# Attention and gated FFN on one core: v product moved to its own body, unread matmuls taken out, two group buffers

**Profile.** One profiled execution on the slowest core, in us unless ns is written; L12 is line 12 of the kernel. 1 busy time (PEld: TensorE's weight loads), 2 busy tenths in 40 slices (PEclk: granted clock), 3 DMA queues, 4 the chain that ended last, 5 costly groups with the idle time before them and its releaser, 6 DMA issues. The chain is left out here.

```text
span 1496.3 us, 25443 instructions
## 1 busy us (share of the span) xinstructions
PE 1391.3 (93%) x7474; PEld 705.6 (47%) x7474; DVE 1103.9 (74%) x1903; ACT 999.7 (67%) x1670; POOL 498.1 (33%) x633
## 2 busy tenths in 40 slices
PE   7989999999999999999999999999999999999775
PEld 4444444544445454444445454444545444444453
DVE  4868778787968788687878878696878878684431
ACT  0555678677677777777677777767777767767331
POOL 2102224233433423333433423343342333332223
PEclk9999999999999999999999999999999999999988
DMA  5030312112120312112030211212031211200000
GB/s 133 13 58 15 57 18 48 26 40 37 34 37 14 60 18 48 30 36 38 13 57 15 57 22 41 34 33 36 14 60 18 50 28 30 40 19 12 11 0 15
DMA packets 54325, 51.17 MB, mean 34 GB/s; under 512 B 10232, under 2 KB 36216, under 8 KB 54264
## 3 DMA queue, kind: packets, MB, share of 16 engines
q1 hardware_dynamic: 54272, 50.50, 17.8%
HBM read 11.61 MB, written 4.19 MB: 11 GB/s over the span
## 5 line engine op out<-in xcount | busy, mean ns | idle before, releaser
L825 DVE TENSOR_REDUCE maxes<-s_ps 128x2 f32<-128x1024 f32 x506 | 615.3, 1216 | 250.6 <-PE s_ps L539 249.8
L675 ACT ACTIVATE probs<-sT_ps 128x512 f32<-128x512 f32 x1024 | 556.9, 599 | 299.5 <-PE sT_ps L520 297.6
L520 PE MATMUL sT_ps<-q_rows,k_rows 26*128 26x512 f32 x1024 | 278.0, 499 | 12.6 <-ACT probs L675 9.4
L552 PE MATMUL o_ps<-probs,v_cols 128*16 128x512 f32 x2048 | 274.3, 608 | 1.6 <-ACT o_group L586 1.6
L539 PE MATMUL s_ps<-k_rows,q_rows 24*128 24x512 f32 x1012 | 254.2, 498 | 17.5 <-DVE maxes L825 13.6
L520 PEld LDWEIGHTS sT_ps<-q_rows,k_rows 26*128 26x128 f32 x1024 | 103.7, 183 | 336.0 <-issue 192.8
L420 PE MATMUL fill_ps<-hid_a,h1T 128*128 128x512 f32 x768 | 228.4, 424 | 22.6 <-DVE hid_a L713 14.2
L420 PE MATMUL fill_ps<-hid_a,h2T 128*128 128x512 f32 x768 | 229.8, 418 | 4.9 <-ACT pre L579 4.7
L420 PEld LDWEIGHTS fill_ps<-hid_a,h1T 128*128 128x128 f32 x768 | 134.2, 192 | 86.2 <-issue 33.0
L420 PEld LDWEIGHTS fill_ps<-hid_a,h2T 128*128 128x128 f32 x768 | 132.6, 190 | 50.6 <-issue 21.5
L579 ACT ACTIVATE pre<-fill_ps,sh 128x512 f32<-128x512 f32 x128 | 88.0, 688 | 91.8 <-PE fill_ps L420 90.5
(11 more groups left out here) (102 smaller groups left out, 1645.1 us busy)
## 6 DMA issues: line engine op xcount, KB each, us to landing
q_rows<-q_split SPq DMA_DIRECT2D x256, 48.0 KB
k_rows<-k_split SPq DMA_DIRECT2D x256, 48.0 KB
o_chan<-o_group SPq DMA_DIRECT2D x256, 32.0 KB
x_in<-in_L_attn_x SPq DMA_DIRECT2D x16, 256.0 KB, 3.0
x_res<-in_L_attn_x SPq DMA_DIRECT2D x16, 256.0 KB, 3.3
out_x<-y_out SPq DMA_DIRECT2D x16, 256.0 KB, 3.2
q_rows<-max_rows SPq DMA_DIRECT2D x128, 8.0 KB
gated<-in_L_ffn_h_w SPq DMA_DIRECT2D x1, 1024.0 KB, 8.1
```

Source lines behind the costliest of these rows:

```text
L520: nc.tensor.matmul(sT_ps[:, sT_bank(u), :], k_rows[strip, g, P * kt:P * kt + P], q_rows[strip, g, :], start=True, stop=True).then_inc(sT_d ...
L552: last = nc.tensor.matmul(o_ps[32 * i:32 * i + 2 * D, :], v_cols[:, kt, 4 * g + i, :], probs[:, t % 2, i, :], start=(kt == 0), stop=(kt == 3))
L675: nc.scalar.activation(probs[:, t % 2, i, :], sT_ps[:, sT_bank(u), :], ACT.Exp, scale=SCALE).then_inc(exp_done, 1)
L825: nc.vector.reduce_max(maxes[:, g % 2, qt, i:i + 2], banks, AX.X).then_inc(max_done, 1)
```

**Timings so far.**

| quantity | value |
|---|---|
| median of three runs | 1497.65 us |
| profiled execution, its time | 1498.16 us |
| profiled execution, its span | 1496.3 us |
| mean granted TensorE clock | 0.978 |
| TensorE busy | 1391.3 us, 93% |
| VectorE busy | 1103.9 us, 74% |
| ScalarE busy | 999.7 us, 67% |
| GpSimd busy | 498.1 us, 33% |
| one steady body (623.20 to 706.69 us) | 83.49 us, TensorE busy 80.41 us |

**Task.**

```python
x = x + layernorm(attn(layernorm(x)))
x = x + layernorm(ffn(layernorm(x)))

def attn(x):
    q, k, v = split(x @ qkv_w + qkv_b)             # 16 heads of 8 channels
    p = softmax(q @ k.T * 8 ** -0.5)
    return (p @ v) @ proj_w + proj_b

def ffn(x):                                        # ternary weights, one scale per output
    h = silu((x @ w1.T) * w1_s) * ((x @ w2.T) * w2_s)
    h = gelu((h @ h1.T) * h1_s)
    h = gelu((h @ h2.T) * h2_s)
    return (h @ w3.T) * w3_s
```

**Modification.** Product v of batch b is computed at steps 0 and 1 of body b (two blocks of tokens at each), where it was at steps 31 to 34 of body b - 1 (one block at each); it takes PSUM bank 0 instead of 1. VectorE copies it at step 1 instead of 34, and GpSimd places groups 0 to 2 at the start of the body. The six unread matmuls at step 3 go; those at step 34 stay. The group values have two buffers with a semaphore each, `y_post` and `proj_out` have memory of their own, and the transfers stand in another order.

```diff
@@ -29,9 +29,9 @@
 
 
 FILLS = (
-    [("w3", -3, "act", 1), ("w3T", -3, "dve", 1), ("h2_0", -2, "act", 0), ("xT", 1, "act", 1), ("max1", 0, "act", 1),
+    [("v", 0, "dve", 0), ("w3", -3, "act", 1), ("w3T", -3, "dve", 1), ("h2_0", -2, "act", 0), ("xT", 1, "act", 1), ("max1", 0, "act", 1),
      ("h2_1", -2, "act", 0), ("q", 1, "act", 1), ("proj", -1, "act", 1), ("projT", -1, "dve", 1), ("h2_2", -2, "act", 0),
-     ("k", 1, "act", 1), ("max2", 0, "act", 1), ("h2_3", -2, "act", 0), ("x2T", -1, "act", 0), ("v", 1, "dve", 1)]
+     ("k", 1, "act", 1), ("max2", 0, "act", 1), ("h2_3", -2, "act", 0), ("x2T", -1, "act", 0)]
     + [(f"{n}{o}", -1, e, bank) for o in range(HC) for n, e, bank in (("gate", "act", 1), ("up", "dve", 0))]
     + [("max3", 0, "act", 1), ("h1_0", -1, "act", 0), ("h1_1", -1, "act", 0), ("max0", 1, "act", 1),
        ("h1_2", -1, "act", 0), ("h1_3", -1, "act", 0)]
@@ -148,14 +148,14 @@
         v_tok = sb("v_tok", [P, NT, C])
         maxes = sb("maxes", [P, 2, NT, 4])
         max_split = sb("max_split", [P, 2, NT, MROWS, 4])
-        o_group = sb("o_group", [P, N])
+        o_group = sb("o_group", [P, 2, N])
         o_chan = sb("o_chan", [P, 2, N])
         oT = sb("oT", [P, 2, N], F32R)
         x2T = oT
 
-        y_post = o_chan[:, 0, :].rearrange("p (k c) -> p k c", c=C)
+        y_post = sb("y_post", [P, NT, C])
         mid_norm = y_post
-        proj_out = o_chan[:, 1, :]
+        proj_out = sb("proj_out", [P, N])
         ffn_out = turned
         stats = [sb(f"stats{n}", [P, NT, 6]) for n in range(4)]
         mean_var = [sb(f"mean_var{n}", [P, NT, 2]) for n in range(4)]
@@ -184,7 +184,7 @@
         x_res_loaded = sem("x_res_loaded")
         kq_moved = [sem(f"kq_moved{g}") for g in range(G)]
         max_moved = [sem(f"max_moved{g}") for g in range(G)]
-        o_moved = sem("o_moved")
+        o_moved = [sem(f"o_moved{half}") for half in (0, 1)]
         out_stored = sem("out_stored")
         sT_done = sem("sT_done")
         s_done = sem("s_done")
@@ -328,28 +328,27 @@
                 if not valid(j):
                     return
 
-                wait_apart(sp, (o_emptied, 4 * j + g + 1), (o_scaled, j),
-                           *([(emptied["act"], fill_count(j, "x2T", "act"))] if valid(j - 1) else []))
+                wait_apart(sp, (o_emptied, 4 * j + g + 1), (oT_split, j))
                 for i in range(4):
                     h = 4 * g + i
-                    sp.dma_start(o_chan[D * h:D * h + D], o_group[32 * i:32 * i + 2 * D, :]).then_inc(o_moved, 16)
+                    sp.dma_start(o_chan[D * h:D * h + D], o_group[32 * i:32 * i + 2 * D, g % 2, :]).then_inc(o_moved[g % 2], 16)
 
             def body(b):
                 move_kq(b, 3)
                 move_o(b - 1, 3)
                 move_max(b, 1)
-                move_max(b, 2)
                 if valid(b + 2) and (not isinstance(b, int) or b + 2 >= 1):
                     wait_apart(sp, (emptied["act"], fill_count(b, "xT", "act")))
                     sp.dma_start(x_in[:], xr[b + 2]).then_inc(x_in_loaded, 16)
+                if valid(b - 3):
+                    wait_apart(sp, (out_added, b - 2))
+                    sp.dma_start(outr[b - 3], y_out[:]).then_inc(out_stored, 16)
+                move_o(b, 0)
+                move_max(b, 2)
                 if valid(b):
                     wait_apart(sp, (x_mid_done, b))
                     sp.dma_start(x_res[:], xr[b]).then_inc(x_res_loaded, 16)
-                if valid(b - 3):
-                    wait_apart(sp, (out_added, b - 2))
-                    sp.dma_start(outr[b - 3], y_out[:]).then_inc(out_stored, 16)
                 move_kq(b + 1, 0)
-                move_o(b, 0)
                 move_o(b, 1)
                 move_kq(b + 1, 1)
                 move_max(b, 3)
@@ -391,16 +390,20 @@
                     keep_busy(BUSY_FIRST[u])
                 if b == -1 and u >= 40 and u % 2:
                     keep_busy(3)
-                if b == 0 and u % 4 == 1:
+                if b == 0 and u % 4 == 1 and u > 1:
                     pe.wait_ge(w_lo, min(u // WEIGHT_STEP, TURNED) + 1)
                     keep_busy(4)
                 if b == 0 and u % WEIGHT_STEP == 2:
                     n = u // WEIGHT_STEP
+                    if n == 0:
+                        pe.wait_ge(emptied["dve"], fill_count(b, "v", "dve"))
                     if n < TURNED:
                         turn_weights(n, list(turned_weights())[n][0])
                     else:
                         keep_busy(2)
                 if b == 1 and 4 <= u < 30 and u % 2:
+                    if u == 5:
+                        pe.wait_ge(emptied["dve"], fill_count(b, "v", "dve"))
                     keep_busy(3)
 
             def begin(b, name):
@@ -437,6 +440,13 @@
                 last.then_inc(fill_done, 1)
 
             def fill(b, u):
+                if u in (0, 1) and valid(b):
+                    bank = begin(b, "v") if u == 0 else fill_ps[:, bank_of("v"), :]
+                    for k in (2 * u, 2 * u + 1):
+                        last = split_product(bank[:, P * k:P * k + P],
+                                             [(lambda u: xT[:, u, P * k:P * k + P], lambda v: qkvp[:, v, 2 * C:3 * C])])
+                    if u == 1:
+                        last.then_inc(fill_done, 1)
                 if u == 5 and valid(b - 3):
                     wait(pe, emptied["act"], fill_count(b, "w3", "act"))
                     turn(b, "w3T", lambda k: ffn_out[:, P * k:P * k + P])
@@ -468,13 +478,6 @@
 
                         wait(pe, *((hid_lo_dve, 3 * (b - 2) + u - 2) if u < 6 else (hid_lo_pool, 5 * (b - 2) + u - 2)))
                     hidden(b, "h2", h2T, hid_a, H2_STEPS, u)
-                if 31 <= u < 35 and valid(b + 1):
-                    k = u - 31
-                    bank = begin(b, "v") if k == 0 else fill_ps[:, bank_of("v"), :]
-                    last = split_product(bank[:, P * k:P * k + P],
-                                         [(lambda u: xT[:, u, P * k:P * k + P], lambda v: qkvp[:, v, 2 * C:3 * C])])
-                    if k == NT - 1:
-                        last.then_inc(fill_done, 1)
                 if u == 32 and valid(b - 1):
                     wait(pe, normed[LN_MID], 4 * b)
                     turn(b, "x2T", lambda k: mid_norm[:, k, :])
@@ -501,8 +504,6 @@
                                          (u, 4))
                     if u == 3:
                         last.then_inc(fill_done, 1)
-                if u == 3 and valid(b - 2):
-                    stay_busy(b, "h2_0", 6)
                 if isinstance(b, int):
                     early(b, u)
 
@@ -582,8 +583,8 @@
                 if not valid(j):
                     return
                 act.wait_ge(pv_done, 16 * j + 4 * g + 4)
-                wait(act, o_moved, 64 * (4 * j + g))
-                nc.scalar.activation(o_group[:], o_ps[:], ACT.Identity).then_inc(o_emptied, 1)
+                wait(act, o_moved[g % 2], 64 * (2 * j + g // 2))
+                nc.scalar.activation(o_group[:, g % 2, :], o_ps[:], ACT.Identity).then_inc(o_emptied, 1)
 
             def gelu(last):
                 act.wait_ge(emptied["act"], last)
@@ -717,6 +718,10 @@
                 if isinstance(b, int) and b == 0 and u % WEIGHT_STEP == 3 and u // WEIGHT_STEP < TURNED:
                     n = u // WEIGHT_STEP
                     split_weights(n, *list(turned_weights())[n][1:])
+                if u == 1 and valid(b):
+                    dve.wait_ge(fill_done, fill_count(b, "v"))
+                    wait(dve, v_placed, 4 * b)
+                    nc.vector.tensor_copy(v_tok[:], tokens_of_bank("v")).then_inc(emptied["dve"], 1)
                 if u == 2 and valid(b - 2):
 
                     wait_apart(dve, (gelu_done, 4 * (b - 2) + 1))
@@ -740,7 +745,8 @@
                 if u == 13 and valid(b - 3):
                     aggregate(LN_OUT, b - 3)
                 if 8 <= u < 12 and valid(b - 1):
-                    dve.wait_ge(o_moved, 256 * b)
+                    dve.wait_ge(o_moved[0], 128 * b)
+                    dve.wait_ge(o_moved[1], 128 * b)
                     part = slice(P * (u - 8), P * (u - 7))
                     nc.vector.reciprocal(o_chan[:, 1, part], o_chan[:, 1, part]).then_inc(sums_inverted, 1)
                 if u == 12 and valid(b - 1):
@@ -771,10 +777,6 @@
                 if u == 28:
                     if valid(b - 1):
                         aggregate(LN_MID, b - 1)
-                if u == 34 and valid(b + 1):
-                    dve.wait_ge(fill_done, fill_count(b, "v"))
-                    wait(dve, v_placed, 4 * (b + 1))
-                    nc.vector.tensor_copy(v_tok[:], tokens_of_bank("v")).then_inc(emptied["dve"], 1)
                 if u == 25 and valid(b + 1):
 
                     wait_apart(dve, (emptied["act"], fill_count(b, "k", "act")))
@@ -886,7 +888,7 @@
             def place_v(j, g):
                 if not valid(j):
                     return
```

(7 more changed lines are left out.)

**Effect.** Change in run time: +5.4%.

The changed kernel takes 1581.23 us (median of four, 1569.11 to 1584.08) against 1497.58 us before in the same comparison: 1.0544 times the time, 95% interval 1.0488 to 1.0599. That is 84 us slower, where 1501 us had been forecast. The profiled execution took 1581.44 us at a mean granted TensorE clock of 0.936 (0.978 before).

What follows compares the result with a forecast made beforehand. The prediction took TensorE, busy for 93% of the span, to bound the kernel. Its terms netted about +0.2 us in each of 16 bodies, +3 us, giving 1501 us, range 1482 to 1513.

Steps and rivals of the forecast that it cites:

- the treatment of GpSimd: Start of the body: GpSimd's splits become late by some 0.3 to 0.5 us, behind VectorE's later split and maximum.
- Steps 0 to 5: Body start: TensorE sum about -0.1 us (1.45 off, 1.85 on); next maximum, scores and GpSimd's splits 0.3 to 0.5 late.
- The size of v: At steps 0 to 5: four blocks of three matmuls at up to 0.55 us, pipelined estimate 1.85 us.
- the forecast's 714: Steps 0 to 5: VectorE's split of the hidden values, ending at 712.20 before, was to move to about 714.
- Steps 31 to 36: TensorE loses 1.85 us of v, but waits for normalisation and ScalarE's eviction take up the freed time; almost no gain.
- The strongest way to the other side: TensorE's work decides, VectorE keeps up: 16 times 1.45 us off, 1474 us; part likelier than all; faster overall 0.36.
- the forecast's sum: Net over steps 0 to 5 and 31 to 36: about +0.2 us in each of 16 bodies, +3 us.

**Why the prediction was wrong.**

The forecast was 1501 us, some 3 us slower, in a range of 1482 to 1513; the kernel took 1581.23 us, 1.0544 times the time before (1.0488 to 1.0599).

**The main cause is a collision of GpSimd and VectorE at step 45, which the forecast did not see.** (A body of the pipeline has 64 steps.) Taking the adds that place v out of the second half of the body moved GpSimd's two long splits of `hid_b` (5.09 us together) ahead of VectorE's last cast and split of `hid_a`, which had run at 0.50 and 0.69 us and now take 2.40 and 2.71. The h1 product on TensorE (hidden values times the weights h1) waits 4.64 us for them instead of 0.72, in each of 13 bodies. With one added wait that makes GpSimd start these splits behind VectorE's, the changed kernel took 1490.5 us, 0.9957 times the kernel before (0.9936 to 0.9978). With nothing but the `hid_b` splits put ahead of the adds for one group of v, the kernel before took 1575.43 us, 1.0536 times (1.0505 to 1.0566). Both directions thus show the same cause and nearly its whole size.

The two VectorE instructions end 0.28 us after the first `hid_b` split (716.39 to 719.00) and 0.54 us after the second (to 721.48): each lasts about as long as the GpSimd instruction beside it. The Trainium skill, page "SBUF — State Buffer", section "Who interferes with whom", says that a cast in a two-port mode, or a VectorE instruction with two inputs from SBUF beside a GpSimd one that reads SBUF, shares an interface with GpSimd, and that whoever comes second is blocked until the first has finished. The traces agree with that rule: 2.40 and 2.71 us when GpSimd was first, 0.43 and 0.69 when it was held back. No run here shows the mode of the cast by itself.

**The step that failed** is the treatment of GpSimd. The forecast named GpSimd only at the start of the body, where its splits were to become late by 0.3 to 0.5 us. For the adds that place v it had no term at all, neither for what they delay at their new place nor for what they had kept back at their old one, and the second was worth the whole loss. The trace before had it: the adds there filled 2.04 us up to 772.07, and the `hid_b` splits began at 772.03, when VectorE's split had ended at 771.96. It even had the collision itself: in the last two bodies with an h1 product, where no adds for v are left, the split took 2.74 and 2.73 us and TensorE waited 2.09 and 2.08. The short adds had been a spacer, though nothing in the program said so.

**The clock.** The forecast left out a lower clock altogether. Behind the wait of 4.64 us the granted clock was 0.50 from 722.08 to 725.50, the lower of its two levels (1.2 instead of 2.4 GHz), 0.57 to 728.73 and 1.00 again from there to 732.00: 38 matmuls that took 6.03 us at a granted clock of 1.00 before took 8.08 us at 0.72. With 19 unread matmuls that fill the wait, the changed kernel took 1551.45 us, 1.0381 times the kernel before (1.035 to 1.0412). By the ratios the loss is 81 us (84 by the medians): about 24, uncertain by some 10, are the clock's, and about 57 are the delay.

**Steps 0 to 5, right in kind.** It was said that leaving out six unread matmuls and adding v would nearly cancel out on TensorE, and that VectorE's next maximum, the scores behind it and GpSimd's splits would become late by 0.3 to 0.5 us. From the first scores of the body to the first h2 product it is 7.42 us before (706.69 to 714.11) and 7.42 us after (745.50 to 752.92). The maximum begins 0.23 us late (7.53 us into the body before, 7.76 after), and the scores behind it are not late (9.44 us in both). GpSimd's two splits end 1.55 us late (9.10 and 10.65 us), behind twelve adds for v that last to 753.66; of that TensorE shows little, as the output matmuls of step 7 begin 11.46 us into the body before and 11.60 after: 0.14 us late. The size of v was too large: v and half of w3 take 2.93 us (745.94 to 748.87), and that half alone took 1.58 before (707.13 to 708.71), so v is 1.35 us here and not 1.85. VectorE's split ends at 752.02, 6.52 us into the body, where the forecast's 714 was 7.3.

**Steps 31 to 36, right with a small miss.** It was said that the freed time becomes waiting. From the second scores pair of step 28 to the second gate product it is 11.62 us before (744.85 to 756.47) and 11.34 after (783.67 to 795.01): of the four blocks of v that stood there, 0.53 to 0.55 us each, TensorE keeps 0.28 us.

**The strongest way to the other side**, that the block of six unread matmuls at step 3 comes off whole and the time is 1474 us, did not happen either. With the block put back into the changed kernel it took 1590.52 us, 1.0644 times the kernel before (1.0614 to 1.0674), so leaving it out is worth about 1% there. With the collision removed by the added wait, the whole change is a gain of 0.4%, where the forecast's sum, 0.2 us more in each of 16 bodies, was a loss of 0.2%: without the collision the time, 1490.5 us, is near the forecast, but on the other side of the time before. How much the single parts give in that state was not tried.

**What to carry to other kernels.**

When work is moved away on an engine, ask what it had kept back: the next piece of that engine's queue starts earlier, and may meet another engine in the middle of its critical work. GpSimd's long instructions belong behind VectorE's casts and two-input operations that TensorE waits for, by a semaphore and not by luck. In a profile after a change, look first for an instruction whose work is unchanged and whose duration is not.

**What was not expected of the hardware.**

Here the length of GpSimd's instructions mattered, not their presence. Without any beside them VectorE's cast and split took 0.43 and 0.69 us, in the kernel with the added wait. Beside four short adds (128x32, 2.04 us together) the cast took 0.50 us and the split 0.69; beside the 128x1024 splits, 2.61 us for the first, they took 2.40 and 2.71. The adds themselves took 2.04 us for four beside those VectorE instructions, 1.32 us in the kernel with the two pieces exchanged, where they ran later, and 0.88 us where VectorE was idle (group 0 in the kernel before, at 753.47).

The clock can be low behind a much shorter wait too. In the steady body of the kernel after, a wait of 0.65 us for a maximum ends at 775.63; the granted clock is 1.00 up to there and 0.58 from there to 779.65, and the eight output matmuls take 1.91 us, as behind the wait of 4.64. But the length of the wait does not tell it alone: in the same body, behind a wait of 0.69 us that ends at 788.57, the granted clock is 1.00 to 791.88. In the kernel before, the wait at the same place, 0.64 us up to 736.79, is followed by 0.58 to 740.83, and in the next body, 0.65 us up to 822.79, the clock stays at 1.00 to 826.80. What decides between these was not tried.
